# Sparse graph attention on one core: groups finished one stage earlier, output stores moved behind the loads, the last steps rewritten

**Profiler page.** One profiled execution on the slowest core, in us unless ns is written; L12 is line 12 of the kernel. 1 busy time (PEld: TensorE's weight loads), 2 busy tenths in 40 slices (PEclk: granted clock), 3 DMA queues, 4 the chain that ended last, 5 costly groups with the idle time before them and its releaser, 6 DMA issues. The chain is left out here.

```text
span 743.6 us, 11791 instructions
## 1 busy us (share of the span) xinstructions
PE 576.2 (77%) x3025; PEld 361.7 (49%) x3059; DVE 535.6 (72%) x2033; ACT 517.9 (70%) x418; POOL 435.1 (59%) x678
## 2 busy tenths in 40 slices
PE   0848897786887978787788788877778779867884
PEld 0414564553555555454445555554444455544573
DVE  1446788676778786878878877777777787866653
ACT  0756587676788786778788877777778887748211
POOL 2014566566677575757766665666666765646652
PEclk9987899799988897999988999999999998896655
DMA  8999999999999999999999999999999999995010
GB/s 356 322 427 430 423 421 423 428 419 417 422 399 420 414 429 426 424 428 427 426 426 428 426 427 428 427 425 429 426 427 427 429 424 426 426 375 236 22 30 15
DMA packets 34823, 285.57 MB, mean 384 GB/s; under 512 B 5881, under 2 KB 14225, under 8 KB 18417
## 3 DMA queue, kind: packets, MB, share of 16 engines
q1 hardware_dynamic: 20544, 272.64, 87.2%
q0 software_dynamic: 5120, 8.42, 3.2%
q10 hardware_dynamic: 9136, 4.26, 2.0%
HBM read 283.18 MB, written 4.19 MB: 386 GB/s over the span
## 5 line engine op out<-in xcount | busy, mean ns | idle before, releaser
L514 ACT ACTIVATE adj_squared<-adj_sb 128x4096 bf16<-128x4096 int32 x128 | 461.7, 3609 | 17.4 <-DMA adj_sb<-in_adj 16.8
L638 PE MATMUL fold<-adj_sb,bit_ident 128*128 128x512 bf16 x1023 | 300.7, 443 | 7.6 <-DMA adj_sb<-in_adj 4.6
L455 POOL DMA_INDIRECT nb<-in_x,index x160 | 165.7, 1036 | 100.9 <-issue 66.2
L638 PEld LDWEIGHTS fold<-adj_sb,bit_ident 128*128 128x128 bf16 x1024 | 109.2, 107 | 148.9 <-issue 57.6
L347 POOL TENSOR_SCALAR edge_row<-row_iota,edge_in 128x128 f32<-128x128 int32 x186 | 113.8, 623 | 0.3 <-DVE edge_in L913 0.3
L636 PE MATMUL fold<-col_no,ident_bf 128*128 128x512 bf16 x96 | 38.9, 405 | 92.6 <-DMA adj_sb<-in_adj 92.5
L435 POOL TENSOR_SCALAR empty_diag<-ident,counts 128x128 f32<-128x128 f32 x64 | 47.4, 745 | 106.1 <-PE x_att_ps L689 74.0
L852 DVE MAX8 top_map<-fold 128x8 f32<-128x512 f32 x128 | 87.8, 696 | 29.9 <-PE fold L638 28.2
L534 ACT ACTIVATE y_out<-y,shift,rstd 128x128 f32<-128x128 f32 x64 | 28.1, 486 | 96.4 <-POOL shift L426 96.4
L636 PEld LDWEIGHTS fold<-col_no,ident_bf 128*128 128x128 bf16 x128 | 15.9, 124 | 122.6 <-issue 100.2
L686 PE MATMUL x_att_ps<-spread,nb 128*128 128x128 f32 x384 | 68.1, 323 | 0.6 <-POOL spread L414 0.6
(11 more groups left out here) (107 smaller groups left out, 699.8 us busy)
## 6 DMA issues: line engine op xcount, KB each, us to landing
adj_sb<-in_adj SPq DMA_DIRECT2D x128, 2048.0 KB, 11.3
out<-y_out ACTq DMA_DIRECT2D x32, 128.0 KB, 13.6
nb<-in_x,index POOLq DMA_INDIRECT x160, 6.2
W_sb<-in_L_gnn_W ACTq DMA_DIRECT2D x1, 64.0 KB, 7.7
x_sb<-in_x SPq DMA_DIRECT2D x4, 0.5 KB, 17.6
a_sb<-in_L_gnn_a ACTq DMA_DIRECT2D x2, 0.5 KB, 15.1
```

The source lines that it names most:

```text
L455: nc.gpsimd.indirect_dma_start(out=nb_of(j, g)[:, c, :], out_offset=None, in_=x[:, :], in_offset=bass.IndirectOffsetOnAxis(ap=index[:, g, ...
L514: nc.scalar.activation(adj_squared[:, h % 2, :], adj_sb[:, h % LOAD_SLOTS, :], ACT.Square, accum_out=half_sum[:, h:h + 1]).then_inc(square ...
L638: last = nc.tensor.matmul(fold[:, h % LOAD_SLOTS, :], bit_ident[:, b, :], adj_low[:, h % LOAD_SLOTS, b * FOLD:(b + 1) * FOLD, 0], start=Fa ...
```

**Old kernel.**

- time, median of 3 runs: 744.22 us (743.67 to 744.83)
- profiled execution: 745.41 us, span 743.6 us
- PE (TensorE) busy: 576.2 us, 77%
- DVE (VectorE) busy: 535.6 us, 72%
- ACT (ScalarE) busy: 517.9 us, 70%
- POOL (GpSimd) busy: 435.1 us, 59%
- DMA: 285.57 MB, mean 384 GB/s

**Task.**

```python
x = normal(8192, 128); adj = bernoulli(0.000244141, (8192, 8192)).astype(int32)
h = x @ W
e = (h @ a[:128, 0])[:, None] + (h @ a[128:, 0])[None, :]
e = where(e > 0, e, 0.2 * e)
e = where(adj > 0, e, -9e15)
x = layernorm(x + elu(softmax(e, axis=1) @ h), axis=-1)   # eps 1e-5
```

**Modification.** A group is finished in the fourth stage: ScalarE's exponential and VectorE's `finish` are done in the step in which the weighted sum and the product with W are made, and the sum stands right behind the first fold of the step. ScalarE squares halves 2 and 3 after the small operations of the step. `finish` writes over `x_sb`, and so does `scale`; `y` and `y_out` are gone. The stores leave from `x_sb` on the SyncE queue behind the last load, in six pieces plus one for each of the last two groups, where ScalarE's queue had stored each group as it was scaled. The two last steps are plain steps, and what follows them is reordered: spread weights of the last two groups on VectorE, their own PSUM banks, a shorter norm with the scaling on VectorE, the count of rows to be redone inside VectorE's waits, and other numbers of warming products. The part for rows that must be redone reads x once more.

```diff
+        STORES = [(0, 12), (12, 24), (24, GROUPS * BODIES - 5)] + [(GROUPS * BODIES - k, GROUPS * BODIES - k + 1)
+                                                                   for k in (5, 4, 3)]
...
         final = (BODIES - 1, GROUPS - 1)
         back1, back2, back3, back4, back5 = (stage(*final, k) for k in range(1, 6))
         is_final = lambda j, g: isinstance(j, int) and (j, g) == final
+        is_late = lambda j, g: isinstance(j, int) and (j, g) in (back1, final)
+        in_pair = lambda bank: bank.rearrange("p (t c) -> p t c", c=256)
+        h_of = lambda j, g: in_pair(fold[:, g, :]) if is_late(j, g) else h_ps
+        x_att_of = lambda j, g: in_pair(fold[:, 2, :]) if is_final(j, g) else x_att_ps
+        tiles_of = lambda j, g: bass.ds(j * BODY + g * PAIR, PAIR)
         nb_of = lambda j, g: nb[:, GROUPS if is_final(j, g) else g, :, :]
...
+        def spread_weights(eng, j, g):
+            spare = pool_spare if eng is nc.gpsimd else dve_spare
+            hold(eng, edge_w_ready, count(j, g), spare)
+            if not (first(j) and g == 0):
+                hold(eng, summed, count(j, g) - 1, spare)
+            for t in range(PAIR):
+                for k, c in enumerate(SPANS[t]):
+                    if eng is nc.vector:
+                        last_one = eng.tensor_scalar(spread[:, t, k, :], edge_row[:, g, t, k, :], edge_w[:, c:c + 1],
+                                                     None, ALU.mult)
+                if eng is nc.gpsimd:
+                    mine = edge_w[:, SPANS[t][0]:SPANS[t][0] + SPAN]
+                    last_one = eng.tensor_tensor(spread[:, t, :, :], edge_row[:, g, t, :, :],
+                                                 mine.unsqueeze(2).to_broadcast([P, SPAN, P]), ALU.mult)
+            last_one.then_inc(spread_ready, 1)
...
                 step(*back1)
                 step(*final)

-                for g in range(GROUPS):
-                    sp.wait_ge(out_stored[g], 16 * BODIES)
+                for lo, hi in STORES:
+                    sp.wait_ge(scaled, hi)
+                    nc.sync.dma_start(out_tiles[:, lo * PAIR:hi * PAIR, :], x_sb[:, lo * PAIR:hi * PAIR, :]
+                                      ).then_inc(out_stored, 16)
+                for k, (j, g) in enumerate((back1, final)):
+                    sp.wait_ge(late_scaled, k + 1)
+                    nc.sync.dma_start(out_tiles[:, tiles_of(j, g), :], x_sb[:, tiles_of(j, g), :]
+                                      ).then_inc(out_stored, 16)
+                sp.wait_ge(out_stored, 16 * (len(STORES) + 2))
...
-                def spread_weights(j, g):
-                    hold(pool, edge_w_ready, count(j, g), pool_spare)
-                    if not (first(j) and g == 0):
-                        hold(pool, summed, count(j, g) - 1, pool_spare)
...

                     hold(pool, stats_ready, count(j, g), pool_spare)
+                    if not first(j):
+                        hold(pool, scaled, count(j, g) - GROUPS, pool_spare)
                     pool.sem_clear(p_step)
                     v = Steps(pool, p_step)
                     v.after(nc.gpsimd.tensor_tensor(var_eps[:], mean_var[:, g, :, 1], eps_all[:], ALU.add))
...
+
+                def late_factors(j, g):
+                    hold(pool, late_ready, g + 1, pool_spare)
+                    nc.gpsimd.tensor_tensor(rstd[:, g, :], late_var[:, g, :], minus_half[:], ALU.pow
+                                            ).then_inc(late_norm, 1)
...
                         tally(*p1)
                         gather(*p1)
                     if p2:
-                        spread_weights(*p2)
+                        spread_weights(nc.gpsimd, *p2)
                     if p1:
                         edges_to_rows(nc.gpsimd, *p1)

                 steps(pool, step)
-
-
-                norm_factors(*back5)
-                mark_empty(*back2)
-                tally(*back2)
-                gather(*back2)
-                spread_weights(*back3)
-                edges_to_rows(nc.gpsimd, *back2)
-                tally(*back1)
-                edges_to_rows(nc.gpsimd, *back1)
+                step(*back1)
+
+
                 norm_factors(*back4)
                 mark_empty(*back1)
+                tally(*back1)
                 gather(*back1)
-                spread_weights(*back2)
+                edges_to_rows(nc.gpsimd, *back1)
+                spread_weights(nc.gpsimd, *back2)
                 tally(*final)
+                gather(*final)
+                mark_empty(*final)
                 norm_factors(*back3)
-                gather(*final)
-                spread_weights(*back1)
                 norm_factors(*back2)
-                mark_empty(*final)
-                spread_weights(*final)
-                norm_factors(*back1)
-                norm_factors(*final)
+                late_factors(*back1)
+                late_factors(*final)
...
                 def exp_elu(j, g):
                     act.wait_ge(h_made, count(j, g))
-                    nc.scalar.activation(z_exp[:], h_ps[:, :, 0:D], ACT.Exp).then_inc(elu_exp, 1)
+                    if not first(j):
+                        act.wait_ge(h_read, count(j, g) - GROUPS)
+                    nc.scalar.activation(z_exp[:, g, :, :], h_of(j, g)[:, :, 0:D], ACT.Exp).then_inc(elu_exp, 1)

                 def copy_sums(j, g):
                     act.wait_ge(summed, count(j, g))
-                    nc.scalar.copy(x_att[:], x_att_ps[:, :, 0:P]).then_inc(x_att_ready, 1)
+                    if not (first(j) and g == 0):
+                        act.wait_ge(h_made, count(j, g) - 1)
+                    nc.scalar.copy(x_att[:], x_att_of(j, g)[:, :, 0:P]).then_inc(x_att_ready, 1)

                 def scale(j, g):
                     act.wait_ge(norm_ready, count(j, g))
-                    if not first(j):
-                        act.wait_ge(out_stored[g], j * 16)
-                    for t in range(PAIR):
-                        last = nc.scalar.activation(y_out[:, g, t, :], y[:, g, t, :], ACT.Identity,
+                    for t in range(PAIR):
+                        tile = j * BODY + g * PAIR + t
+                        last = nc.scalar.activation(x_sb[:, bass.ds(tile, 1), :], x_sb[:, bass.ds(tile, 1), :], ACT.Identity,
                                                     bias=shift[:, g, t:t + 1], scale=rstd[:, g, t:t + 1])
                     last.then_inc(scaled, 1)

-                def store(j, g):
-                    act.wait_ge(scaled, count(j, g))
-                    nc.scalar.dma_start(out_tiles[:, bass.ds(j * BODY + g * PAIR, PAIR), :],
-                                        y_out[:, g, :, :]).then_inc(out_stored[g], 16)
-
                 def step(i, g):
-                    now, p1, p2, p3, p4 = (stage(i, g, k) for k in range(5))
+                    now, p2, p3, p4 = (stage(i, g, k) for k in (0, 2, 3, 4))
                     square_half(*now, 0)
+                    if p3:
+                        copy_sums(*p3)
                     square_half(*now, 1)
                     if p4:
                         scale(*p4)
-                        store(*p4)
-                    if p3:
-                        copy_sums(*p3)
-                    square_half(*now, 2)
                     if p2:
                         exp_weights(*p2)
-                    square_half(*now, 3)
                     if p3:
                         exp_elu(*p3)
+                    square_half(*now, 2)
+                    square_half(*now, 3)

                 steps(act, step)
-
-
-                square_half(*back1, 0)
-                square_half(*back1, 1)
-                scale(*back5)
-                store(*back5)
-                copy_sums(*back4)
-                square_half(*back1, 2)
-                exp_weights(*back3)
-                square_half(*back1, 3)
-                exp_elu(*back4)
-                square_half(*final, 0)
-                square_half(*final, 1)
-                square_half(*final, 2)
-                exp_weights(*back2)
-                scale(*back4)
-                store(*back4)
-                square_half(*final, 3)
-                copy_sums(*back3)
-                exp_elu(*back3)
-                scale(*back3)
-                store(*back3)
+                step(*back1)
+                step(*final)
+
+
+                exp_weights(*back1)
                 copy_sums(*back2)
                 exp_elu(*back2)
-                exp_weights(*back1)
-                scale(*back2)
-                store(*back2)
-                exp_weights(*final)
                 copy_sums(*back1)
                 exp_elu(*back1)
+                scale(*back3)
+                exp_weights(*final)
+                scale(*back2)
                 copy_sums(*final)
                 exp_elu(*final)
-                scale(*back1)
-                store(*back1)
-                scale(*final)
-                store(*final)
...
@@ -679,40 +681,40 @@
```

(223 more changed lines are left out.)

13 lines of the change are left out of this document (6 added, 7 removed).

**Estimate beforehand.** The prediction took the adjacency transfers to bound the kernel where most of the change acts. From 744.2 us it took 10 (loads), 5 (arrears of folds) and 5 (last chain), giving 724 us, range 714 to 735.

**After the run.** The kernel now needs 2.4% less time.

The kernel after takes 727.54 us (724.49 to 729.09, 4 runs) against 744.44 us before; the ratio is 0.9763, with a 95% interval of 0.9734 to 0.9792. The profiled execution took 726.79 us, its span is 725.0 us.

What follows compares the result with a forecast made beforehand.

Steps and rivals of the forecast that it cites:

- The stores hold 2.0% of 500 us, so moving them gives the loads 10 us: Steady part, 100 to 600 us: with the stores taken out, the loads use their 2.0% share of the DMA engines, 10 us.
- The engines are 70 to 77% busy, so the new order should cost nothing: Within a step of about 20 us: TensorE, VectorE and ScalarE have room, so reordering costs nothing with four slots between load and use.
- a loop of waits longer than the loads' 20 us: ScalarE's halves 2 and 3 wait on older groups; slots come free late, 32 steps lose about 1 us each: 752 us; slower 0.07.
- the first steps: Start of the kernel: the sum 744.2 - 10 - 5 - 5 holds no term for it.
- 5 us off the arrears: Last landing (about 685 us) to last fold (694.95), ten us of arrears: ScalarE's and TensorE's last two halves back to back save 5 us.
- 5 us off the last chain: From the last counts (698.95 us): older group's finish, another group's sums leave, shorter factors and scaling; more TensorE work against; net about 5 us.
- The stores did fit under the ending: After the last load: the moved stores fit under the ending of 40 us.

**Why the prediction was right, and which of its steps missed.**

The direction and the size came out: 724 us was forecast, 727.54 measured, from 744.44. The terms of the sum did not fare as well, and that their total came so close is in part luck. Forecast were 10 us off the loads, 5 off the arrears of folds behind the last landing, and 5 off the chain behind the last fold. The two profiled executions show 5.7, 9.8 and 3.2.

**The main cause.** The gain of 16.9 us has two parts. About 5.4 us is the rewritten ending (the last two steps run as plain steps, and what follows them reordered): with it alone the kernel took 739.2 us. About 11.7 us is the new order within a step (the sums behind the first fold, halves 2 and 3 squared last, a group finished one stage earlier) together with the stores behind the loads. Each alone, on top of the new ending, gave 2 to 3 us, which is within the spread of the runs: the order without the stores' move 737.3 us, the stores' move without the order 736.6 us. Both together gave 727.5 us.

The steady part is limited by how fast slots come free for the adjacency loads and by the DMA rate, and the traces show what each change gives. The order keeps more loads outstanding: between 130 and 600 us the median from issue to landing was 13.3 us with both and 13.8 with the order alone, against 11.3 before and 10.6 with the stores' move alone, with either ending. Only then does the share that the stores leave turn into loads: the load queue moved 194.3 MB in that stretch with both, 190.4 MB before, which is 9.2 us at 427 GB/s.

**"The stores hold 2.0% of 500 us, so moving them gives the loads 10 us": the step that failed as stated.** On the kernel before, the move alone gave 743.7 us (ratio 0.9974, 0.9946 to 1.0002), and the load queue moved 190.6 MB between 130 and 600 us against 190.4 with the stores in place; the mean rate fell from 424 to 418 GB/s. A DMA share of 1.0 was read as a full pipe, but the share stayed near 1.0 in stretches of 2 us in which the rate was 365 to 398 GB/s. So the step took for granted that the queue always had a load waiting to use the share, and in the old order it had not. In the new order the same move was worth 9.8 us (737.3 to 727.5), the size forecast, of which 7.9 us had come by the issue of the last load. What in the old order keeps the queue from being fed is not settled by a run. The traces point at ScalarE: in the old order it waits in nearly every step, 96.4 us in 31 waits, for GpSimd's norm factors, which need a `finish` that VectorE does only at the start of the same step, and halves 2 and 3 are squared behind that wait. In the new order the `finish` lies half a step earlier, and one wait of 7.9 us is left. No run changed that wait alone. Moving only the sums left it in place (100.8 us) and made the kernel slower, 767.7 us against 736.6.

**"The engines are 70 to 77% busy, so the new order should cost nothing": right in the steady part, but not for that reason.** The danger that the prediction named, a loop of waits longer than the loads' 20 us, is real, and busy shares do not show it. On top of the new ending the order by itself cost nothing (737.3 us with it, 739.2 without). (The 752 us given for it does not follow from its own terms: 1 us in each of 32 steps on top of 724 is 756.) With a group finished one stage later, and all else as in the kernel after, the time was 792.7 us: the 2.3 us of VectorE's finishing then stand in a loop of edge weights, lists, routing, scores, folds of halves 2 and 3, and shares, which took 22.5 us in the step looked at, where the loads alone need about 20, and left the load queue short in between (175.8 MB between 130 and 600 us). So what finishing a group earlier does here is to take this work out of the loop and put it into VectorE's wait for the folds. That makes the rest of the order affordable. Whether another place in the longer pipeline would do the same was not tried.

**A term that the sum put at nothing, the first steps: missed.** The kernel after loses loads at the start: 316, 374, 347 and 364 GB/s in the four tens of us from 80 to 120, where the kernel before had 423, 415, 430 and 429. That is a mean of 350 against 424, or about (424 - 350) / 424 x 40 = 7 us. The loss belongs to the new order: with the old one and the new ending these 40 us ran at 427 GB/s, or 426 with the stores moved too. ScalarE waits up to 12.7 us there for the first softmax scores, with halves 2 and 3 still unsquared. Giving ScalarE its old order back in two early steps, with half 2 squared ahead of the exponential, moved the last load's issue from 660.8 to 657.9 us, but the time, 725.4 us, is not told apart from 727.5. So ScalarE's order is a part of the loss of rate, and the rest is open.

**"5 us off the arrears": too small, and its reason incomplete.** The prediction put the last landing before at 685 us from the median of all loads; it was at 682, so the arrears were 13.0 us, not 10. They went down to 3.2 us, and the last landing came 5.7 us sooner, not 10. The two belong together: measured from the issue of the last load, which moved by 13.3 us, the way to the last fold only went from 20.9 to 18.8 us, since the last load now took 15.6 us to land and not about 8. What the prediction did not see in the old ending is that the loads ran dry in it, between 59 and 311 GB/s from 666 to 674 us, as ScalarE stood 9.9 us waiting for GpSimd's norm factors with two halves unsquared. With the ending alone rewritten the last load was issued 5.2 us sooner, and the time fell by 5.4 us.

**"5 us off the last chain": 3.2 us.** Finishing an older group left the part ahead of the last scores, but TensorE's queue there filled up again, with the sums and products of the group before last and eight warming products. From the last counts to the last scores it was 22.6 us before (698.95 to 721.56) and 22.6 us after (684.19 to 706.82). The gain lies behind the scores. About 1.6 us of it is that a group's sums no longer stand ahead of the products of the last shares, which now start 1.1 us after the scores (706.82 to 707.93) and not 2.7 (721.56 to 724.28). About 2.1 us is the way from the last copy of the sums to the end of the span, 11.1 us before (from 732.54) and 9.0 after (from 716.02), with its shorter factors and the scaling on VectorE. The stores did fit under the ending, as forecast: near 686 us, 39 us before the end of the span, the rate fell to 15 GB/s, and only gathers and the small last stores came after.

**What to carry to other kernels.**

A DMA share of 1.0 does not say that freed bandwidth turns into more loads. Look at the rate in windows shorter than a step and at the time from issue to landing. Here the rate dipped within a step while the share stayed near 1.0, and taking the stores away gave almost nothing until the order that releases the slots was changed. In a software pipeline whose engines each work in a fixed order, the parts of a reordering aren't additive: the good order without the earlier finish made the kernel 48 us slower than it was before, and the move of the sums without the rest of the order 23 us slower. And look at the first and last steps separately, as an order that suits the steady state can starve the loads there.

**What the runs showed of the hardware.**

- Small operations are cheap and their place is not: moving 2.3 us of VectorE work half a step later, to the start of the next step of about 20 us, cost 65 us over the kernel (792.7 against 727.5).
- Stores in small rows ran slower than the loads: in the kernel after, 289 to 304 GB/s between 676 and 684 us, when only stores (512 bytes per row) and gathers were left, at a share of 0.92 to 1.04, against 427 GB/s in the steady part. The Trainium skill ("DMA: Bandwidth & Descriptors", Why small descriptors are slow) names a fixed cost per packet and per descriptor; that the rate is lower with small pieces agrees. The parts of that cost are not shown here, nor how much comes from the other direction of the transfer.
- With the group finished one stage later, TensorE stood idle 2.5 us for VectorE (up to 413.7 us), and the granted clock then fell to 0.50, its lower level (1.2 GHz), from 416 to 422 us. The eight products of a fold took 3.41 us there, and the eight of the next fold, as the clock rose back to 2.4 GHz, 1.94 us. So such a wait lengthens the loop a second time. "TensorE: Matmul & The Clock Gate" of the Trainium skill (What's actually happening) says that the throttled state is the default and that activity lifts it; the granted clock above, 0.50 after the wait and 1.00 again from 424 us, moves that way.
